# Spreading the mixing chunks of each feed-forward supertile two slots apart, and moving its input items up by four slots

## The chip, the cores and the metric

The kernel runs on the 8 cores of one Trainium2 chip. Each core computes on its own half of one of four sequences; the cores exchange nothing. The metric is the device time of the slowest core, in microseconds (us); lower is better. Each core has five engines with their own instruction streams: PE (TensorE, matrix products and transposes through the identity), DVE (VectorE), ACT (ScalarE), POOL (GpSimd) and SP (SyncE, which here only issues DMAs). They meet through semaphores alone.

## The reference

The reference is one layer of a "sandwich" network on x of shape (4, 4096, 1024): a windowed attention block and a feed-forward block, each between two layer norms and with a residual. The feed-forward block is the part that matters here:

```
x = x + layernorm(attention(layernorm(x)))            # 16 heads of 64, rotary, window 512
y = layernorm(x)                                      # "items": one 128-row tile each
y_prev = y shifted by one row (zero in front)
xr = mu_r * y + (1 - mu_r) * y_prev                   # the mixing
xk = mu_k * y + (1 - mu_k) * y_prev
r  = sigmoid(xr @ W_r.T)                              # "fr" units
k  = square(relu(xk @ W_k.T))                         # "fk" units
x  = x + layernorm(r * (k @ W_v.T))                   # "fv" units
```

## The kernel before

Attention runs tile by tile (17 query tiles of 128 rows). The feed-forward block runs on four supertiles, 0 to 3, of 512 rows each. A supertile is 24 units on PE, each one product of 8 matmuls of 128x512: eight "fk" (rows of W_k, moving operand xk, line 708), eight "fr" (line 720) and eight "fv" (line 735), in the order of `UNITS`: fk 0 to 7, fr 0 to 3, fv 0, fv 1, fr 4, fr 5, fv 2, fv 3, fr 6, fr 7, fv 4 to 7.

The order of every instruction is written out by hand, in a table of slots. All engines walk through the same slot numbers n, and on each engine whatever the table holds for slot n is issued in a fixed order of kinds. A slot is no time: it only says what stands ahead of what in one engine's queue. Supertile s begins at slot 329 + 24 s, and one unit stands in each of its 24 slots.

What prepares supertile s runs beside the units of supertile s - 1, and the feed-forward output of supertile s - 1 runs there too:

- **Items.** For each of four row tiles: a load from HBM ("ld", SP), its statistics ("stats3", DVE, lines 779 to 782), 1/std ("rstd3", ACT, lines 934 and 936), the normalization ("norm3", DVE, line 792, into one of two halves of `kqnat`), a transposition on PE ("tx", line 695) and a copy by ACT into `x2T` (line 967).
- **Differences.** Eight chunks c of y - y_prev ("dif", POOL, line 834, 128x512 bf16 each). The first waits until the fourth item is in `x2T`, and is preceded by a small copy of the last column of the former supertile (line 829).
- **Mixing.** Eight chunks ("mix", DVE), each of two scalar_tensor_tensor instructions, xk (line 813) and xr (line 815). The first fk unit of a supertile waits for all eight chunks; the semaphore is raised by chunk 7 alone.
- **Output.** "ff" (DVE, lines 849 and 852) multiplies an fv product by its r, which also frees the PSUM bank and the r buffer, and takes statistics; after two of them line 855 closes the statistics of an output tile g. Then "rstd4" (ACT, lines 934 and 936), "nb4" (POOL, line 1136), "t2" (ACT, line 1083), "ob" (POOL, line 1144, adds the residual) and the store (SP).
- **ACT** also empties the fk products (lines 973 and 977) and makes r from the fr products in three steps (lines 988, 990, 992). There are four r buffers, so r of unit u waits for ff of unit u - 4.

PE's products go to six PSUM banks in turn: each unit or transposition waits until the one six places ahead of it has been emptied. The names in the rows are those of the buffers, which are used again: `kqnat` holds normalized items, `sneg` the feed-forward output, `qEO` the r, `Pn`/`xb` the xk halves, `PT`/`xr` the xr halves.

Within a slot DVE issues norm3, then stats3, then ff, then mix; ACT the fk, then fr, then the copy of tx, then rstd3, rstd4, t2; POOL dif, then nb4, then ob. The lines that say what the chunks wait for:

```
ve.wait_ge(S["dif"], u + 1)                                   # each mixing chunk
gp.wait_ge(empty_sem("tx", 4 + 4 * sup), ...)                 # first difference: fourth item copied
if j == 0: pe.wait_ge(S["mix"], sup + 1)                      # first fk unit
```

Of the kernel before, what the change touches and what calls it, by code (L numbers as in the profile page):

```python
# [74 lines left out]
F_OFF = 329  # L75
# [2 lines left out]
          ("fv", 2), ("fv", 3), ("fr", 6), ("fr", 7), ("fv", 4), ("fv", 5), ("fv", 6), ("fv", 7)])  # L78
EARLY_SLOT = {"stats3": 54, "rstd3": 56, "norm3": 58, "tx": 60}
MASK_OFF = -3  # L80
PREP = 23
ITEM_STEP = 2
ITEM_SLOT = {"ld": -6, "stats3": -1, "rstd3": -1, "norm3": 1, "tx": 3}
MIX0 = 316
MIX0_STEP = 1
MIX_LEAD = 9

DIF0 = 191
DIF_STEP = 15
DIF_LEAD = 4  # L90
OUT_LAG = {"ff": 2, "rstd4": 2, "nb4": 2, "t2": 3, "ob": 3, "store": 7, "res": 0}
WF_SLOT = {"wfk": 303, "wfr": 310, "wfv": 321}
WF_STEP = 6
# [11 lines left out]
def slot_table():  # L105
    table = {}
    for t in range(NT):
        steps = {} if t < QT0 else {w: TS * t + off for w, off in {**MM_SLOT, **STEP_SLOT}.items()}
        steps.update(HEAD_SLOT.get(t, {}))
        if t < 3:  # L110
            steps.update({"k0": KG + t, "k1": KG + t})
        elif t == 3:
            steps.update({"q0": QG, "q1": QG})
        if t == 0:
            steps.update({"v0": V0_SLOT["3"], "v1": V0_SLOT["3"]})
        for what, n in steps.items():
            assert (what, n) not in table
            table[(what, n)] = t
    for t in range(4, 8):
        table[("mask", TS * t + MASK_OFF)] = t  # L120
    for i in range(5):
        for what, off in EARLY_SLOT.items():
            table[(what, TS * (QT0 + i) + off)] = i
    for i in range(5, 17):
        sup, o = divmod(i - 1, 4)
        for what, off in ITEM_SLOT.items():
            table[(what, F_OFF + 24 * sup - PREP + ITEM_STEP * o + off)] = i
    for c in range(8):
        table[("mix", MIX0 + MIX0_STEP * c)] = c
        for sup in range(1, 4):  # L130
            table[("mix", F_OFF + 24 * sup - MIX_LEAD + c)] = 8 * sup + c
            table[("dif", F_OFF + 24 * sup - MIX_LEAD + c - DIF_LEAD)] = 8 * sup + c
        table[("dif", DIF0 + DIF_STEP * c)] = c
    for sup in range(4):
        for i, (kind, j) in enumerate(UNITS):
            n = F_OFF + 24 * sup + i
            table[(kind, n)] = 8 * sup + j
            if kind == "fv":
                table[("ff", n + OUT_LAG["ff"])] = 8 * sup + j
                if j % 2 == 1:  # L140
                    for what in ("rstd4", "nb4", "t2", "ob", "store", "res"):
                        table[(what, n + OUT_LAG[what])] = 4 * sup + j // 2
    for what, n in WF_SLOT.items():
        for c in range(4):
            table[(what, n + WF_STEP * c)] = c
    for c in range(4):
        table[("vc", V0_SLOT[str(c)])] = c
    for i in range(24):
        table[("cast", CAST0 + CAST_STEP * i)] = i
    return table  # L150


AT = slot_table()
N_LAST = max(max(n for what, n in AT), TS * (NT - 1) + S_OFF + 15 + max(AV_LAG, OEV_LAG)) + 1

# [1108 lines left out]
```

## Time and profile before

| | |
|---|---|
| time of the slowest core, median of 3 runs | 722.7 us (722.23 to 723.15) |
| profiled execution: its span on the slowest core (core 0) | 721.0 us (the eight cores 714.4 to 721.0) |
| PE busy | 608.8 us, 84% |
| DVE busy | 552.3 us, 77% |
| ACT busy | 535.3 us, 74% |
| POOL busy | 249.0 us, 35% |
| mean granted TensorE clock, core 0 | 0.965 of full |

The span is the time from the first to the last instruction of core 0 in the profiled execution, and no other time of that execution is given; the median of the runs is 1.7 us above it, for what lies ahead of and behind the span. On core 0 the feed-forward block lies between 502.9 us and the end. "Idle" in a row stands in brackets at its end, with the instruction that ended it. A row with xN merges N instructions that follow each other, and its second number is the time from the first start to the last end. Instructions of DVE overlap a little at their ends, so the pace of a chain is read from start to start.

### The profile page before, as it was taken

The page shows a single profiled execution, that of the slowest core. Times are in us where ns is not written, and L with a number is a line of the kernel's source. Part 1 is how long each engine was busy: PE and PEld are TensorE (multiplying, and loading weights), DVE is VectorE, ACT ScalarE, POOL GpSimd, SP SyncE. Part 2 cuts the span into 40 slices and gives each one's busy share as a digit, 9 for nine tenths or more (in the row PEclk, how much of TensorE's full clock was granted, in tenths as well). Part 3 has the DMA queues.
Part 4 walks back from the last instruction along what each step waited for, and adds up shares of the span by engine and source line. Part 5 has one row for each costly group of instructions (what it writes and reads, how often), then busy time and mean ns, then how long its engine had stood idle before and what let it go on. Part 6 is the DMA issues. An engine that isn't in the chain of part 4 may idle for free.

```text
span 721.0 us, 15773 instructions; the slowest of 8 cores (714.4 to 721.0 us)
## 1 busy us (share of the span) xinstructions
PE 608.8 (84%) x4594; PEld 326.7 (45%) x4680; DVE 552.3 (77%) x1108; ACT 535.3 (74%) x1060; POOL 249.0 (35%) x219
## 2 busy tenths in 40 slices
PE   0988788988888999988988999865998798896994
PEld 0444454545555545555555455433553343343441
DVE  3573689999999989888888988989639839759234
ACT  2126779889989988988898988865894695684774
POOL 3562032242242253254245124301027437336204
PEclk9999999999999999999999999995999999899898
DMA  7999979988988989989989877899907344222304
GB/s 155 170 201 167 143 145 181 158 171 158 158 162 158 159 161 176 173 149 186 184 132 191 146 140 155 141 246 224 245 2 238 113 147 146 102 74 104 123 8 175
DMA packets 202738, 111.21 MB, mean 154 GB/s; under 512 B 181408, under 2 KB 184736, under 8 KB 202272
## 3 DMA queue, kind: packets, MB, share of 16 engines
q1 hardware_dynamic: 197536, 95.52, 61.1%
q0 software_dynamic: 5120, 14.68, 14.3%
q8 instruction: 40, 0.66, 0.4%
q14 instruction: 42, 0.34, 0.2%
HBM read 62.99 MB, written 23.59 MB: 120 GB/s over the span
## 4 chain that ended last, share of the span: by engine, by line
PE 46%; DVE 18%; issue 13%; ACT 7%; DVEq 6%; DMA 5%; POOL 3%; ACTq 2%; POOLq 0%; SPq 0%
PE PS L525 18%; PE PS L588 6%; PE PS L708 5%; PE PS L679 4%; DMA PT<-Pn 4%; PE PS L720 3%; DVE sneg L769 3%; PE PS L609 3%; DVEq L851 3%; PE PS L518 3%; ACT Pn L952 3%; PE PS L538 3%; DVE tmpAB L750 2%; DVE tmpAB L747 2%; DVE PT L815 2%
## 5 line engine op out<-in xcount | busy, mean ns | idle before, releaser
L769 DVE CUSTOM_DVE_ANT_0 sneg<-PS,mqs 128x640 f32<-128x640 f32 (+1 forms) x272 | 215.9, 814 | 52.0 <-PE PS L588 47.8
L952 ACT ACTIVATE Pn<-sneg,nm 128x640 bf16<-128x640 f32 (+1 forms) x272 | 220.7, 813 | 26.4 <-DVE nm L769 26.2
L1113 POOL TENSOR_TENSOR kqnat<-tmpAB 128x512 bf16<-128x512 f32 x74 | 94.1, 1274 | 295.5 <-DVE tmpAB L750 293.7
L525 PE MATMUL PS<-wbig,xll 128*128 128x512 bf16 x730 | 173.1, 379 | 10.7 <-DVE tmpAB L750 8.6
L588 PE MATMUL PS<-kT,qEO 128*128 128x128 bf16 (+3 forms) x646 | 111.9, 278 | 21.7 <-DVE nm L769 21.1
L525 PEld LDWEIGHTS PS<-wbig,xll 128*128 128x128 bf16 x768 | 69.4, 97 | 82.7 <-issue 11.7
L588 PEld LDWEIGHTS PS<-kT,qEO 128*128 128x128 bf16 x656 | 54.1, 99 | 64.0 <-issue 34.9
L679 PE MATMUL PS<-wout_b,oTs 128*128 128x512 bf16 x257 | 62.0, 382 | 6.0 <-DVE sneg L849 3.1
L609 PE MATMUL PS<-v_nat,PT 128*128 128x64 bf16 x1344 | 62.5, 194 | 1.3 <-DMA PT<-Pn 1.3
L747 DVE TENSOR_TENSOR tmpAB<-PS,sb_tabs 128x512 f32<-128x512 f32 x74 | 50.8, 687 | 12.6 <-PE PS L538 8.5
L609 PEld LDWEIGHTS PS<-v_nat,PT 128*128 128x128 bf16 x1344 | 53.2, 99 | 13.5 <-issue 2.9
L735 PE MATMUL PS<-wbig,xll 128*128 128x512 bf16 x250 | 57.9, 383 | 0.3
L849 DVE TENSOR_TENSOR sneg<-PS,qEO 128x512 f32<-128x512 f32 x32 | 21.9, 685 | 46.7 <-PE PS L735 37.9
L934 ACT ACTIVATE st<-st,sb_consts 128x1 f32<-128x1 f32 x70 | 20.4, 291 | 47.2 <-DVE st L907 18.3
L952 ACT ACTIVATION_READ_ACCUMULATOR Pn<-sneg,nm 128x1 f32 x272 | 51.8, 191 | 0.0
L750 DVE TENSOR_TENSOR tmpAB<-PS,sb_tabs 128x512 f32<-128x512 f32 x74 | 50.4, 681 | 0.0
L1126 POOL TENSOR_TENSOR xb<-xb,t 128x1024 f32<-128x1024 f32 x17 | 40.1, 2360 | 3.2 <-ACT t L1065 3.2
L735 PEld LDWEIGHTS PS<-wbig,xll 128*128 128x128 bf16 x256 | 25.3, 99 | 31.2 <-issue 1.7
L679 PEld LDWEIGHTS PS<-wout_b,oTs 128*128 128x128 bf16 x272 | 24.5, 97 | 32.9 <-issue 7.5
L518 PE MATMUL PS<-sb_ident,kqnat 128*128 128x128 bf16 x296 | 22.6, 219 | 17.7 <-POOL kqnat L1113 15.6
L708 PE MATMUL PS<-Pn,wbig 128*128 128x512 bf16 x126 | 30.1, 398 | 7.8 <-DVE PT L815 7.7
L708 PE MATMUL PS<-xb,wbig 128*128 128x512 bf16 x123 | 31.2, 403 | 6.3 <-DVE xr L815 5.9
(93 smaller groups left out, 940.0 us busy)
## 6 DMA issues: line engine op xcount, KB each, us to landing
xb<-x_ext SPq DMA_DIRECT2D x20, 512.0 KB, 5.1
x2spill<-xb SPq DMA_DIRECT2D x17, 512.0 KB, 2.9
wbig<-wqkv POOLq DMA_DIRECT2D x12, 512.0 KB, 24.1
wbig<-wff SPq DMA_DIRECT2D x12, 512.0 KB, 5.0
kT<-x2spill SPq DMA_DIRECT2D x9, 512.0 KB, 5.5
out<-kT SPq DMA_DIRECT2D x9, 512.0 KB, 2.9
tmpAB<-x2spill SPq DMA_DIRECT2D x8, 512.0 KB, 6.0
v_nat<-x2spill SPq DMA_DIRECT2D x7, 512.0 KB, 6.0
```

What stands on the lines that cost most here:

```text
L518: last = pe.transpose(PSb[:, col + c * 128:col + (c + 1) * 128], src[:, base + c * 128:base + (c + 1) * 128], ident[:])
L525: last = pe.matmul(PSf[:, col:col + 512], xlt_part(t, c * 128, 128), wslice(base, c, lo, 512), start=(c == 0), stop=(c == 7))
L588: last = pe.matmul(PSf[:, col:col + nb * 128], qq[:, qc:qc + 128], kT[:, kc:kc + nb * 128], start=True, stop=True)
L609: last = pe.matmul(PSf[:, col:col + 64], PT[:, pc:pc + 128], v_nat[:, vc:vc + 64], start=(kb == first_kb), stop=(kb == 4))
L679: last = pe.matmul(PSf[:, col:col + 512], oTs[:, c * 128:(c + 1) * 128], wout_b[:, c * 1024 + h * 512:c * 1024 + h * 512 + 512], start=(c ...
L708: last = pe.matmul(PSf[:, col:col + 512], wslice(1, c, j * 128, 128), xk_half[sup % 2][:, c * 512:c * 512 + 512], start=(c == 0), stop=(c ...
L735: last = pe.matmul(PSf[:, col:col + 512], kaT[:, c * 512 + o * 128:c * 512 + o * 128 + 128], wslice(2, c, h * 512, 512), start=(c == 0), s ...
L747: ve.tensor_tensor(bass.AP(tmpAB, toff, [[2048, 128], [64, 8], [32, 2], [1, 32]]), bass.AP(PS, base, [[4096, 128], [64, 8], [32, 2], [1, 3 ...
L750: ve.tensor_tensor(bass.AP(tmpAB, 1024 + toff, [[2048, 128], [64, 8], [32, 2], [1, 32]]), bass.AP(PS, base + 32, [[4096, 128], [64, 8], [- ...
L769: ve.tensor_tensor_reduce(out=sneg[:, dst + lo:dst + 640], in0=PSf[:, col + lo:col + 640], in1=mqs[:, mcol + lo:mcol + 640], scale=-0.125, ...
L952: sc.activation(Pn[:, dst + lo:dst + 640], sneg[:, src + lo:src + 640], AF.Exp, bias=nm[:, hc:hc + 1], scale=-1.0, accum_out=rs[:, hc:hc + ...
L1113: gp.tensor_tensor(dst[:, (i % 2) * 512:(i % 2) * 512 + 512], tmpA[:, toff:toff + 512], tmpB[:, toff:toff + 512], ALU.add).then_inc(S["nat ...
```

## The change

Three tables of slots are changed; no instruction is added, removed or altered in itself.

- The eight mixing chunks stood in the eight consecutive slots -9 to -2, counted from the first slot of their own supertile. Now they stand at -11, -10, -8, -7, -5, -4, -2, -1 for supertile 1, and at -15, -13, -11, -9, -7, -5, -3, -1 for supertiles 2 and 3.
- The difference of a chunk stood four slots ahead of its mixing; now it stands two slots ahead.
- The items of supertiles 2 and 3 (load, statistics, 1/std, normalization, transposition) stand four slots earlier. Their transpositions stood at slots 3, 5, 7, 9 of the supertile before and now stand at 0, 2, 4, 6. Items of supertile 1 stay.

```
-PREP = 23
+PREP = {1: 23, 2: 27, 3: 27}
-MIX_LEAD = 9
+MIX_AT = {1: (-11, -10, -8, -7, -5, -4, -2, -1), 2: (-15, -13, -11, -9, -7, -5, -3, -1),
+          3: (-15, -13, -11, -9, -7, -5, -3, -1)}
+DIF_AHEAD = 2
-DIF_LEAD = 4
...
-            table[(what, F_OFF + 24 * sup - PREP + ITEM_STEP * o + off)] = i
+            table[(what, F_OFF + 24 * sup - PREP[sup] + ITEM_STEP * o + off)] = i
...
-            table[("mix", F_OFF + 24 * sup - MIX_LEAD + c)] = 8 * sup + c
-            table[("dif", F_OFF + 24 * sup - MIX_LEAD + c - DIF_LEAD)] = 8 * sup + c
+            table[("mix", F_OFF + 24 * sup + MIX_AT[sup][c])] = 8 * sup + c
+            table[("dif", F_OFF + 24 * sup + MIX_AT[sup][c] - DIF_AHEAD)] = 8 * sup + c
```

The changed file has one line more near its top, so every line number in it is one higher than in the file before (813 becomes 814, and so on).

**First place: DVE, from the last attention output (`onat`) in supertile 0.** Before, two ff (of fv 0 and fv 1) stand ahead of mixing chunk 0 of supertile 1:

```order
L874 TENSOR_TENSOR onat<-PS,rl 128x512
L849 TENSOR_TENSOR sneg<-PS,qEO 128x512
L852 BN_STATS st<-sneg 128x6
L849 TENSOR_TENSOR sneg<-PS,qEO 128x512
L852 BN_STATS st<-sneg 128x6
L855 BN_AGGR st<-st 128x2
L813 SCALAR_TENSOR_TENSOR Pn<-PT,sb_mus,x2T 128x512
L815 SCALAR_TENSOR_TENSOR PT<-PT,sb_mus,x2T 128x512
```

Now:

```order
L875 TENSOR_TENSOR onat<-PS,rl 128x512
L814 SCALAR_TENSOR_TENSOR Pn<-PT,sb_mus,x2T 128x512
L816 SCALAR_TENSOR_TENSOR PT<-PT,sb_mus,x2T 128x512
L850 TENSOR_TENSOR sneg<-PS,qEO 128x512
L853 BN_STATS st<-sneg 128x6
L814 SCALAR_TENSOR_TENSOR Pn<-PT,sb_mus,x2T 128x512
L816 SCALAR_TENSOR_TENSOR PT<-PT,sb_mus,x2T 128x512
L850 TENSOR_TENSOR sneg<-PS,qEO 128x512
L853 BN_STATS st<-sneg 128x6
L856 BN_AGGR st<-st 128x2
```

Chunk 0 now stands ahead of the ff of fv 0, and chunk 1 between the two ff.

**Second place: DVE, around chunk 7 of supertile 1.** Before, chunk 7 is followed by the statistics of an attention tile (L905, L907), the ff of fv 5, and only then by the statistics of the first item of supertile 2:

```order
L849 TENSOR_TENSOR sneg<-PS,qEO 128x512
L852 BN_STATS st<-sneg 128x6
L813 SCALAR_TENSOR_TENSOR Pn<-PT,sb_mus,x2T 128x512
L815 SCALAR_TENSOR_TENSOR PT<-PT,sb_mus,x2T 128x512
L905 BN_STATS st<-t 128x6
L907 BN_AGGR st<-st 128x2
L849 TENSOR_TENSOR sneg<-PS,qEO 128x512
L852 BN_STATS st<-sneg 128x6
L855 BN_AGGR st<-st 128x2
L779 BN_STATS st<-tmpAB 128x6
L780 BN_STATS st<-tmpAB 128x6
L782 BN_AGGR st<-st 128x2
```

Now, from the normalization of that first item to chunk 7 (the last two rows):

```order
L793 TENSOR_SCALAR kqnat<-tmpAB,st 128x1024
L780 BN_STATS st<-xb 128x6
L781 BN_STATS st<-xb 128x6
L783 BN_AGGR st<-st 128x2
L850 TENSOR_TENSOR sneg<-PS,qEO 128x512
L853 BN_STATS st<-sneg 128x6
L814 SCALAR_TENSOR_TENSOR Pn<-PT,sb_mus,x2T 128x512
L816 SCALAR_TENSOR_TENSOR PT<-PT,sb_mus,x2T 128x512
L906 BN_STATS st<-t 128x6
L908 BN_AGGR st<-st 128x2
L850 TENSOR_TENSOR sneg<-PS,qEO 128x512
L853 BN_STATS st<-sneg 128x6
L856 BN_AGGR st<-st 128x2
L814 SCALAR_TENSOR_TENSOR Pn<-PT,sb_mus,x2T 128x512
L816 SCALAR_TENSOR_TENSOR PT<-PT,sb_mus,x2T 128x512
```

The statistics and the normalization of the next supertile's first item, the statistics of its second, the attention statistics and the ff of fv 5 have come to stand ahead of chunk 7. The same holds (without the attention statistics) ahead of chunk 7 of supertile 2; ahead of chunk 7 of supertile 3, which has no items behind it, only the ff of fv 5.

**Third place: POOL, differences of supertile 2.** Before, six differences stand ahead of the first ob (L1144):

```order
L829 COPY x2T<-x2T 128x8
L834 TENSOR_TENSOR xr<-x2T 128x512 x5
L1136 TENSOR_SCALAR st<-st 128x1
L834 TENSOR_TENSOR xr<-x2T 128x512
L1144 TENSOR_TENSOR v_nat<-v_nat,sneg 128x1024
L834 TENSOR_TENSOR xr<-x2T 128x512 x2
```

Now five do, and the last one stands behind the second ob:

```order
L830 COPY x2T<-x2T 128x8
L835 TENSOR_TENSOR xr<-x2T 128x512 x5
L1137 TENSOR_SCALAR st<-st 128x1
L1145 TENSOR_TENSOR v_nat<-v_nat,sneg 128x1024
L835 TENSOR_TENSOR xr<-x2T 128x512 x2
L1137 TENSOR_SCALAR st<-st 128x1
L1145 TENSOR_TENSOR v_nat<-v_nat,sneg 128x1024
L835 TENSOR_TENSOR xr<-x2T 128x512
```

Supertile 3 is the same. For supertile 1 the first ob stands behind the fourth difference and the second behind the seventh. On PE only the transpositions move (each two units earlier, the first now ahead of fk 0), on ACT their copies and the rstd3, on SP the loads of items by a few places.

## Rows read from the trace of the kernel before

**Rows 1.** Waits after 540 us on core 0: who waited, for whom, us, times, longest

```profile
PE PS L708 <- DVE PT L815: 7.7, 2, 5.8
PE PS L708 <- DVE xr L815: 5.9, 1, 5.9
PE PS L679 <- DVE sneg L849: 3.1, 1, 3.1
PE PS L695 <- DVE kqnat L792: 3.0, 2, 2.2
```

**Rows 2.** Timeline of PE, supertiles 0 to 3: start, us, instruction, idle before

```profile
562.92 7.07 PE L708 MATMUL PS<-Pn,wbig 128*128 128x512 bf16 x32 [1.86 <-DVE PT L815]
...
615.51 9.15 PE L708 MATMUL PS<-xb,wbig 128*128 128x512 bf16 x31 [5.90 <-DVE xr L815]
...
666.78 16.02 PE L708 MATMUL PS<-Pn,wbig 128*128 128x512 bf16 x63 [5.80 <-DVE PT L815]
```

**Rows 3.** Granted clock (PEclk) of core 0 right behind the second wait

```profile
616.00:620.00 4.00, 4.00 (x12) 1.36 (x11) 3.73 (x8) 1.26 (x4) 0.27 (x1) 0.53 0.07 25
```

**Rows 4.** Timeline of DVE, second half of supertile 0

```profile
533.47 0.69 DVE L849 TENSOR_TENSOR sneg<-PS,qEO 128x512 f32<-128x512 f32 x1 [2.62 <-PE PS L735]
...
538.46 2.77 DVE L813 SCALAR_TENSOR_TENSOR Pn<-PT,sb_mus,x2T 128x512 bf16<-128x512 bf16 x1 [1.57 <-POOL PT L834]
...
555.91 0.75 DVE L813 SCALAR_TENSOR_TENSOR Pn<-PT,sb_mus,x2T 128x512 bf16<-128x512 bf16 x1
556.58 0.75 DVE L815 SCALAR_TENSOR_TENSOR PT<-PT,sb_mus,x2T 128x512 bf16<-128x512 bf16 x1
...
562.59 0.68 DVE L905 BATCH_NORM_STATS2 st<-t 128x6 f32<-128x512 f32 x1
563.51 0.69 DVE L849 TENSOR_TENSOR sneg<-PS,qEO 128x512 f32<-128x512 f32 x1
```

**Rows 5.** Timeline of DVE, supertile 1

```profile
565.18 0.67 DVE L779 BATCH_NORM_STATS2 st<-tmpAB 128x6 f32<-128x512 f32 x1
...
566.75 0.69 DVE L849 TENSOR_TENSOR sneg<-PS,qEO 128x512 f32<-128x512 f32 x1
...
569.85 2.17 DVE L792 TENSOR_SCALAR kqnat<-tmpAB,st 128x1024 bf16<-128x1024 f32 x1
...
574.43 0.81 DVE L792 TENSOR_SCALAR kqnat<-xb,st 128x1024 bf16<-128x1024 f32 x1 [0.93 <-ACT st L936]
...
590.87 0.69 DVE L849 TENSOR_TENSOR sneg<-PS,qEO 128x512 f32<-128x512 f32 x1 [6.86 <-PE PS L735]
...
594.31 0.82 DVE L813 SCALAR_TENSOR_TENSOR xb<-xr,sb_mus,x2T 128x512 bf16<-128x512 bf16 x1
...
601.51 0.68 DVE L849 TENSOR_TENSOR sneg<-PS,qEO 128x512 f32<-128x512 f32 x1
```

**Rows 6.** Timeline of POOL

```profile
537.32 1.04 POOL L834 TENSOR_TENSOR PT<-x2T 128x512 bf16<-128x512 bf16 x1 [3.73 <-issue]
538.32 2.36 POOL L1126 TENSOR_TENSOR xb<-xb,t 128x1024 f32<-128x1024 f32 x1
540.63 5.83 POOL L834 TENSOR_TENSOR PT<-x2T 128x512 bf16<-128x512 bf16 x4
...
592.54 6.38 POOL L834 TENSOR_TENSOR xr<-x2T 128x512 bf16<-128x512 bf16 x5 [0.21 <-PE PS L735]
...
601.14 2.66 POOL L1144 TENSOR_TENSOR v_nat<-v_nat,sneg 128x1024 f32<-128x1024 f32 x1
```

**Rows 7.** Timeline of ACT, supertiles 1 and 2

```profile
571.71 1.23 ACT L1065 ACTIVATE t<-t,st 128x1024 f32<-128x1024 f32 x1
...
619.18 0.58 ACT L973 ACTIVATE PS<-PS 128x512 f32<-128x512 f32 x1 [1.50 <-PE PS L708]
...
632.80 1.02 ACT L967 ACTIVATE x2T<-PS 128x1024 bf16<-128x1024 bf16 x1
633.71 0.29 ACT L934 ACTIVATE st<-st,sb_consts 128x1 f32<-128x1 f32 x1
```

## What the change does to the time: the prediction

> **What bounds the kernel now.** I read the page first, then the waits of the feed-forward half, then the timelines of PE, DVE, POOL and ACT there. PE is the busiest engine over the whole span, but the change touches only supertiles 1 to 3, so what counts is what PE waits for in that half. The waits say it [rows 1]: PE stood 7.7 + 5.9 = 13.6 us before fk products (L708) because the last mixing instruction (L815) had not ended, 3.1 us before an attention product for a PSUM bank that an ff frees (L849), and 3.0 us before transpositions for a normalization (L792). All end on DVE. The three long waits stand at the starts of supertiles 1, 2 and 3, which I call S1 = 562.92, S2 = 615.51 and S3 = 666.78 [rows 2]. From S3 to the end PE has 54.2 us of products and tail. So the time is S1, plus two periods (52.6 and 51.3), plus a tail that has no items and no mixing in it. At each start the end of chunk 7 on DVE releases PE. The question is therefore when chunk 7 ends, and that is a matter of how much stands ahead of it in DVE's queue.
>
> A wait also costs clock. Behind the 5.90 us of idle time the granted clock is 0.53 of full (the 1.2 GHz level) [rows 3], and 31 matmuls take 9.15 us, where 32 take 7.07 us behind the 1.86 us of idle time [rows 2]: about 2.3 us.
>
> **Durations used.** An ff is two instructions of 0.69, so 1.38; with the closing row it is 565.18 - 563.51 = 1.67, so a pair is 3.05 [rows 4, 5]. Statistics of an item: 566.75 - 565.18 = 1.57 [rows 5]. Attention statistics (L905, L907): 563.51 - 562.59 = 0.92 [rows 4]. A normalization 0.81, of which about 0.73 holds up the queue, but 2.17 when it meets a large POOL instruction [rows 5]. A mixing instruction alone: 556.58 - 555.91 = 0.67 [rows 4]. Beside a difference on POOL both engines go at 5.83 / 4 = 1.46 per instruction, where the difference alone took 1.04 [rows 6]; and the one that met POOL's 2.36 us addition took 2.77 [rows 4, 6].
>
> **Term A, the start of supertile 1.** Chunk 0 cannot start before its difference, which POOL starts at 537.32 [rows 6]; its slot relative to supertile 1 has not moved. Before, the ff of fv 0 and fv 1 ran from 533.47, inside DVE's wait for that difference, and chunk 0 started at 538.46 [rows 4]. Now chunk 0 stands ahead of both ff, so they wait with it and are done behind 538.46. What is new between 538.46 and the end of chunk 7:
> - the two ff, 3.05; attention statistics, 0.92; statistics, normalization and statistics of the next items, 1.57 + 0.73 + 1.57 = 3.87; ff of fv 5, 1.67. Sum 9.5 us.
> - a wait for difference 4, which now stands behind the first ob on POOL. That ob comes after ff, r, rstd4, nb4 and t2 in turn; I reckon the difference done 1.2 us after DVE wants it. +1.2.
> - the mixing itself gets cheaper. From 538.46 to 562.59 before, less the ff of fv 2, 3, 4 (4.43) and one attention statistic (0.60), the 16 instructions took 19.1 us. Now chunk 0 costs the same 2.7 + 1.46 = 4.1, chunk 1 about 1.5, chunk 4 (its first instruction beside difference 5) 1.46 + 0.67 = 2.1, and the other five 1.34 each, since POOL is waiting for ACT or runs beside ff: 14.4. That is -4.7.
>
> A = 9.5 + 1.2 - 4.7 = +6.0: S1 near 568.9. The mixing is the uncertain part: from 16 x 0.67 = 10.7 to the 19.1 of before, so A lies between +2.3 and +10.7; I take the middle value because two of eight chunks meet POOL for certain. Delaying those ff also holds PE: fv 3 needs fv 0's bank and would stand some 3 us, and the product that waited 3.1 us before [rows 1] no longer does. PE ends fv 7 near 560 to 562 either way, some 7 us ahead of chunk 7, so neither decides.
>
> **Term B, supertile 1 to supertile 2 (52.6 us before).** The items moved up should let mixing start early. PE issues fk 0 at S1, now behind a long wait and so at the low clock; ACT took up fk 0 3.67 us after such a start (615.51 to 619.18) [rows 2, 7]. The copy of the fourth item now stands behind fk 6 on ACT. In supertile 2 ACT ran from 619.18 to 633.71 without a gap through seven fk, two copies, four rstd and two t2: 14.5 us [rows 7]. Now it is four copies (0.91 each, 632.80 to 633.71) and three rstd (0.6 each), and in supertile 1 also the attention apply (L1065, 1.2 [rows 7]): 14.5 + 1.8 - 0.6 + 1.2 = 16.9. So the copy ends at S1 + 20.6, and with the POOL copy and difference 0 (about 1.6) chunk 0 starts at S1 + 22.2, where it was 594.31 - 562.92 = 31.4. That is 9 us earlier. But chunks 0 to 2 run beside differences, as they did before in 601.51 - 594.31 = 7.2 us [rows 5]; I take 6.8, so the ff of fv 0 starts at S1 + 29.0, although fv 0 is done near 590.87 - 562.92 - 3.0 (waits [rows 1]) + 1.7 (clock) = 26.6. From there to the end of chunk 7:
> - six ff, 9.15; chunks 3 to 7, one of ten instructions contended, 7.5; the items' 3.87. Sum 20.5.
> - a wait for difference 5, which now stands behind the first ob. Before, that ob ended at 601.14 + 2.66 = 603.80 [rows 6], 9.5 us after the ff of fv 1 (ended 594.31), 1.5 of it behind a difference that no longer stands there. So difference 5 ends up to 8.0 + 1.05 = 9.0 behind that ff, in which DVE has 2.68 + 3.05 = 5.7 of work: a wait of up to 3.3. I take 2.0.
>
> 22.2 + 6.8 + 20.5 + 2.0 = 51.5, and PE follows 0.25 later: 51.7, against 52.6. B = -0.9. What the earlier start gives (DVE's idle time ahead of 590.87 was 6.86 us [rows 5]) is eaten by 3.87 + 1.67 = 5.5 us that have been put ahead of chunk 7. The 3.0 us of waits for a normalization are gone, but PE still arrives 6 us early and waits.
>
> Bounds of B: no contention and no wait for difference 5, -2.4 (ff at 26.6), -0.8, -2.0, together -5.2; on the other side the mixing as contended as before (16.4 instead of 14.3), the full wait of 3.3 and a normalization of 2.17 instead of 0.73, +2.1 + 1.3 + 1.4 = +4.8.
>
> **Term C, supertile 2 to supertile 3 (51.3 us before).** The same without L1065: chunk 0 at S2 + 21.0, ff at 27.8, then 20.5, and 3.0 for difference 5, since the r of fr 5 that ACT must first make is now paced by PE: 51.6. C = +0.3. The same bounds.
>
> **Term D, the tail.** Supertile 3 has neither items nor mixing behind it; PE's idle time ahead of it stays near 6 us, so the low clock behind it stays too. 54.2 us, 0. The moved loads have slack of several us in every supertile.
>
> Sum: 6.0 - 0.9 + 0.3 = +5.4, a span of 726.4; with the 1.7 us by which the median lies above the profiled span, 728.1 us.
>
> By the Trainium skill (SBUF — State Buffer, section "Who interferes with whom") VectorE instructions with two SBUF inputs and GpSimd's share one port pair, and the loser "fully blocks" for the whole instruction. By that rule a mixing instruction and a difference cost 0.67 + 1.04 = 1.71 a pair, and some thirteen pairs would add 3.3 us; the row says 1.46 [rows 6], while the instruction of 2.77 us agrees with the rule. The sum above goes by the rows.
>
> **The rivals.**
> - *The early start pays.* POOL and DVE collide little, chunk 2 is done before fv 0, and difference 5 is ready in time. It decides once chunk 0 starts about 4 us or more ahead of fv 0 and its neighbours go at 0.67. Then B is near -5 and C near -5: 728.1 - 5.2 - 5.0 = 717.9, faster. For it: DVE has 6.86 us of idle time there. Against it: the differences all become free at one moment, the fourth copy, so they must meet the chunks right behind it, as at 594.31.
> - *Difference 0 comes earlier.* The 3.73 us before it have no releaser [rows 6], and DVE ran the two ff in that time. If DVE's work caused them, they go, since DVE is idle there now: A falls to 2.3, time 724.4. Against it: from 592.54 on differences ran beside the ff of fv 1 without such a gap [rows 5, 6].
> - *More collisions.* ob and differences now fall on the normalizations and on more mixing: B and C each +2 or more, 732.
> - *A shift without effect.* DVE's total work is the bound and its order is not: a time within 722.7 +- 1.4. Against it: DVE is idle for 6.86 us in a supertile, so order matters.
>
> **How the numbers follow.** My forecast, 728.1, has 0.60 (its own range 725 to 731); the early start 0.10; difference 0 early 0.10; more collisions 0.13; no effect 0.07. About 0.2%, or 1.4 us, is what a measurement can tell from none. Difference 0 early is still slower, at +0.24%, but its half could fall within 0.2%: faster 0.10, same 0.08, slower 0.82. For 8 in 10 the range leaves out most of the early start and the far end of the collisions: 721.8 to 732.5.
>
> **What would show it.** In the new trace: DVE idle until about 538.4 with no ff before chunk 0; S1 near 569 with PE idle 6 us or more ahead of it and at the low clock behind it; no PE wait for a normalization; chunk 0 of supertile 2 starting 22 us behind S1; a DVE wait for POOL ahead of chunk 5; PE still idle about 6 us at S2 and S3; a tail of 54 us. It would be wrong if PE's idle time at S2 and S3 fell below 3 us, or if S1 stayed within 3 us of 562.9.

## The result, and the profile after

The changed kernel takes 725.86 us (median of 7 runs, 724.44 to 727.18), the kernel before 723.15 (median of 7 runs beside it). The ratio is 1.0045 [1.0033, 1.0058]: 3.3 us slower, 2.4 to 4.2. One of the seven runs of the kernel before (755.25 us) was slow with a lower granted clock on part of the chip, and the ratio leaves it out. I had predicted 728.1 us, 5.4 slower. The direction was right, and so was what releases PE at the start of each supertile. The total lies within the forecast's own range, 725 to 731, but partly by luck: of its four terms one was 3.2 us too high, and two others were 1.0 and 0.85 us too low.

I cut the feed-forward half of every profile into four stretches, by rows that each core has: D0 is the start of difference 0 of supertile 1 on POOL, S1, S2 and S3 are the starts of fk 0 of supertiles 1, 2 and 3 on PE. The table has medians over the eight cores; "difference" and "predicted" are against the kernel before. In these two profiles a stretch differs by at most 0.7 us from core to core.

| us | D0 to S1 | S1 to S2 | S2 to S3 | S3 to end | sum |
|---|---|---|---|---|---|
| before | 25.60 | 52.60 | 51.04 | 53.83 | 183.07 |
| after | 32.60 | 52.55 | 48.15 | 53.54 | 186.84 |
| difference | +7.00 | -0.05 | -2.89 | -0.29 | +3.77 |
| predicted (terms A, B, C, D) | +6.0 | -0.9 | +0.3 | 0 | +5.4 |

So all of the loss lies ahead of supertile 1, nothing was gained in the next period, and nearly 3 us came back in the last one, where I had none.

The page of the profile, slowest core (7), shows less work on DVE than before (552.3 us on core 0, 552.8 on core 7) and a longer span:

```profile
span 723.0 us, 15859 instructions; the slowest of 8 cores (718.1 to 723.0 us)
PE 618.0 (85%) x4680; PEld 327.7 (45%) x4680; DVE 540.8 (75%) x1108; ACT 536.2 (74%) x1060; POOL 244.6 (34%) x219
```

DVE lost some 12 us of busy time and the kernel became slower all the same, so the sum of DVE's work does not set the time. Of the 12 us, 8.7 are in the mixing instructions (69.7 us before, 61.0 now), which meet fewer of POOL's.

The waits of the same core from 540 us on (who waited, for whom, us, times, longest) answer to [rows 1]:

```profile
DVE Pn L814 <- POOL PT L835: 13.3, 4, 8.4
PE PS L709 <- DVE PT L816: 11.2, 2, 7.8
DVE xb L814 <- POOL xr L835: 10.5, 2, 8.4
...
PE PS L709 <- DVE xr L816: 5.8, 1, 5.8
...
PE PS L736 <- DVE sneg L850: 2.8, 1, 2.8
...
PE PS L696 <- DVE kqnat L793: 0.9, 3, 0.4
```

PE's waits for the mixing grew from 13.6 to 17.0 us. Its waits for normalizations shrank from 3.0 to 0.9, and the 3.1 us for the bank of an attention product became 2.8 us at fv 3. DVE's waits for POOL, 23.8 us from 540 on, are mostly the idle time ahead of the first chunk of supertiles 2 and 3 (8.38 and 8.39).

The timeline of PE on core 7 (start, us, instruction, idle before) answers to [rows 2]:

```profile
541.94 2.65 PE L736 MATMUL PS<-wbig,xll 128*128 128x512 bf16 x8 [2.83 <-DVE sneg L850]
...
568.44 6.17 PE L709 MATMUL PS<-Pn,wbig 128*128 128x512 bf16 x16 [7.83 <-DVE PT L816]
...
621.02 5.49 PE L709 MATMUL PS<-xb,wbig 128*128 128x512 bf16 x16 [5.80 <-DVE xr L816]
...
669.25 15.63 PE L709 MATMUL PS<-Pn,wbig 128*128 128x512 bf16 x64 [3.41 <-DVE PT L816]
```

The wait at S1 rose from 1.86 to 7.83 us, the one at S2 stayed (5.90 to 5.80), the one at S3 fell from 5.80 to 3.41. Behind each of them PE is at the 1.2 GHz level for a while: 16 matmuls took 6.17 and 5.49 us, where 16 take 3.62 us later. The windows (start:end, length, then busy us and counts of PE, PEld, DVE, ACT and POOL, PEclk, DMA share, GB/s) give the granted clock, to be set beside [rows 3]:

```profile
569.00:572.00 3.00, 3.00 (x9) 1.03 (x7) 2.81 (x6) 0.00 (x0) 0.05 (x1) 0.50 0.00 1
621.00:624.00 3.00, 2.98 (x8) 1.05 (x9) 2.80 (x6) 0.00 (x0) 0.00 (x0) 0.50 0.60 239
625.00:626.00 1.00, 1.00 (x6) 0.47 (x5) 0.84 (x3) 0.85 (x3) 0.00 (x0) 1.00 0.00 0
```

The timeline of DVE ahead of S1 answers to [rows 4, 5]:

```profile
537.00 2.75 DVE L814 SCALAR_TENSOR_TENSOR Pn<-PT,sb_mus,x2T 128x512 bf16<-128x512 bf16 x1 [7.62 <-POOL PT L835]
...
541.12 0.68 DVE L850 TENSOR_TENSOR sneg<-PS,qEO 128x512 f32<-128x512 f32 x1
...
553.66 1.44 DVE L814 SCALAR_TENSOR_TENSOR Pn<-PT,sb_mus,x2T 128x512 bf16<-128x512 bf16 x1 [2.01 <-POOL PT L835]
...
559.07 0.80 DVE L793 TENSOR_SCALAR kqnat<-tmpAB,st 128x1024 bf16<-128x1024 f32 x1
559.78 0.69 DVE L780 BATCH_NORM_STATS2 st<-xb 128x6 f32<-128x512 f32 x1
...
565.13 0.69 DVE L850 TENSOR_TENSOR sneg<-PS,qEO 128x512 f32<-128x512 f32 x1
...
566.80 0.73 DVE L814 SCALAR_TENSOR_TENSOR Pn<-PT,sb_mus,x2T 128x512 bf16<-128x512 bf16 x1
567.45 0.75 DVE L816 SCALAR_TENSOR_TENSOR PT<-PT,sb_mus,x2T 128x512 bf16<-128x512 bf16 x1
```

Three things are to be seen. DVE stands idle for 7.62 us, the ff of fv 0 waits behind chunk 0 until 541.12, which is 5.3 us behind the start of difference 0 (before, at 533.47 on core 0, it was 3.9 us ahead of it), and the second statistics (559.78) and the ff of fv 5 (565.13) stand between the first chunk and the last. PE starts fk 0 at 568.44, some 0.25 us behind the end of the last mixing instruction (567.45 + 0.75).

The same engine in the two periods that follow, from the first chunk through the wait for POOL to chunk 7:

```profile
590.89 1.44 DVE L814 SCALAR_TENSOR_TENSOR xb<-xr,sb_mus,x2T 128x512 bf16<-128x512 bf16 x1 [8.38 <-POOL xr L835]
...
597.92 0.68 DVE L850 TENSOR_TENSOR sneg<-PS,qEO 128x512 f32<-128x512 f32 x1
...
608.85 1.45 DVE L814 SCALAR_TENSOR_TENSOR xb<-xr,sb_mus,x2T 128x512 bf16<-128x512 bf16 x1 [2.13 <-POOL xr L835]
...
613.66 0.81 DVE L793 TENSOR_SCALAR kqnat<-xb,st 128x1024 bf16<-128x1024 f32 x1
...
619.38 0.73 DVE L814 SCALAR_TENSOR_TENSOR xb<-xr,sb_mus,x2T 128x512 bf16<-128x512 bf16 x1
...
642.34 1.44 DVE L814 SCALAR_TENSOR_TENSOR Pn<-PT,sb_mus,x2T 128x512 bf16<-128x512 bf16 x1 [8.39 <-POOL PT L835]
...
649.37 0.68 DVE L850 TENSOR_TENSOR sneg<-PS,qEO 128x512 f32<-128x512 f32 x1
...
660.34 1.44 DVE L814 SCALAR_TENSOR_TENSOR Pn<-PT,sb_mus,x2T 128x512 bf16<-128x512 bf16 x1 [2.17 <-POOL PT L835]
...
667.57 0.75 DVE L814 SCALAR_TENSOR_TENSOR Pn<-PT,sb_mus,x2T 128x512 bf16<-128x512 bf16 x1 [0.75 <-POOL PT L835]
```

From the ff of fv 0 to the start of chunk 7 it is 619.38 - 597.92 = 21.5 us in the first of them and 667.57 - 649.37 = 18.2 in the second. Between 661 and 668 there is no row of L780, L781, L783 or L793: supertile 3 has no items behind it.

POOL in supertile 0, answering to [rows 6]:

```profile
531.90 0.22 POOL L830 COPY x2T<-x2T 128x8 bf16<-128x8 bf16 x1 [7.28 <-ACT x2T L968]
535.86 1.04 POOL L835 TENSOR_TENSOR PT<-x2T 128x512 bf16<-128x512 bf16 x1 [3.74 <-issue]
...
550.20 2.36 POOL L1145 TENSOR_TENSOR kT<-kT,sneg 128x1024 f32<-128x1024 f32 x1 [1.55 <-ACT sneg L1084]
552.52 2.03 POOL L835 TENSOR_TENSOR PT<-x2T 128x512 bf16<-128x512 bf16 x2
```

The gap ahead of difference 0 is still there, with DVE idle. Difference 4 starts at 552.52, right behind the ob; its chunk starts at 553.66.

### The profile page after: what moved, and what is told of

It is laid out like the page before. It is cut to its first block, busy times and chain, and to the rows that moved or that the text cites. A ratio compares the mean times of both kernels' runs of the same rounds, so it can differ in the third digit from the quotient of the medians.

```text
span 723.0 us, 15859 instructions; the slowest of 8 cores (718.1 to 723.0 us)
## 1 busy us (share of the span) xinstructions
PE 618.0 (85%) x4680; PEld 327.7 (45%) x4680; DVE 540.8 (75%) x1108; ACT 536.2 (74%) x1060; POOL 244.6 (34%) x219
## 4 chain that ended last, share of the span: by engine, by line
PE 54%; DVE 13%; issue 11%; ACT 7%; DVEq 5%; DMA 4%; POOL 3%; ACTq 2%; POOLq 0%; SPq 0%
PE PS L526 20%; PE PS L709 7%; PE PS L589 6%; PE PS L721 5%; PE PS L680 5%; PE PS L610 3%; DVE sneg L770 3%; PE PS L519 3%; DMA PT<-Pn 3%; PE PS L736 2%; PE PS L539 2%; ACT Pn L953 2%; DVE tmpAB L751 2%; DVE tmpAB L748 2%; DVEq L782 2%
## 5 line engine op out<-in xcount | busy, mean ns | idle before, releaser
L526 PE MATMUL PS<-wbig,xll 128*128 128x512 bf16 x768 | 181.0, 379 | 6.3 <-DVE tmpAB L751 4.0
L589 PE MATMUL PS<-kT,qEO 128*128 128x128 bf16 (+3 forms) x656 | 113.8, 279 | 21.0 <-DVE nm L770 20.8
L680 PE MATMUL PS<-wout_b,oTs 128*128 128x512 bf16 x272 | 64.2, 378 | 0.9
L736 PE MATMUL PS<-wbig,xll 128*128 128x512 bf16 x256 | 58.3, 382 | 2.8 <-DVE sneg L850 2.8
L935 ACT ACTIVATE st<-st,sb_consts 128x1 f32<-128x1 f32 x70 | 20.5, 293 | 48.1 <-DVE st L908 16.9
L709 PE MATMUL PS<-Pn,wbig 128*128 128x512 bf16 x128 | 32.6, 418 | 11.2 <-DVE PT L816 11.2
```

The costliest lines, as they stand in the source:

```text
L526: last = pe.matmul(PSf[:, col:col + 512], xlt_part(t, c * 128, 128), wslice(base, c, lo, 512), start=(c == 0), stop=(c == 7))
L589: last = pe.matmul(PSf[:, col:col + nb * 128], qq[:, qc:qc + 128], kT[:, kc:kc + nb * 128], start=True, stop=True)
L680: last = pe.matmul(PSf[:, col:col + 512], oTs[:, c * 128:(c + 1) * 128], wout_b[:, c * 1024 + h * 512:c * 1024 + h * 512 + 512], start=(c ...
L709: last = pe.matmul(PSf[:, col:col + 512], wslice(1, c, j * 128, 128), xk_half[sup % 2][:, c * 512:c * 512 + 512], start=(c == 0), stop=(c ...
L736: last = pe.matmul(PSf[:, col:col + 512], kaT[:, c * 512 + o * 128:c * 512 + o * 128 + 128], wslice(2, c, h * 512, 512), start=(c == 0), s ...
```

## The experiments

My theory after this comparison: PE is released by chunk 7, and what stands ahead of it in DVE's queue sets the time. The items moved up cost where they stand ahead of chunk 7 (supertiles 1 and 2) and pay where there are none (supertile 3); the spread alone only delays the ff. The rivals: the spread brings what was gained in the last period; the waits for POOL, not DVE's own work, hold chunk 7; DVE's ff caused the gap ahead of difference 0. All experiments are edits of the changed kernel, and their line numbers differ a little. Each table row has the same four stretches as above, and PE's idle time ahead of S1, S2 and S3.

| us | D0 to S1 | S1 to S2 | S2 to S3 | S3 to end | sum | idle at S1, S2, S3 | ratio to before |
|---|---|---|---|---|---|---|---|
| before | 25.60 | 52.60 | 51.04 | 53.83 | 183.07 | 2.04, 5.89, 5.97 | |
| after | 32.60 | 52.55 | 48.15 | 53.54 | 186.84 | 7.82, 5.80, 3.41 | 1.0045 [1.0033, 1.0058] |
| items only | 30.75 | 54.01 | 48.01 | 53.76 | 186.53 | 3.80, 4.15, 3.05 | 1.0055 [1.0034, 1.0076] |
| spread only | 31.58 | 57.01 | 55.34 | 54.80 | 198.73 | 8.12, 6.28, 6.28 | 1.0241 [1.0168, 1.0315] |
| supertile 1 as before | 30.75 | 52.84 | 48.66 | 53.77 | 186.02 | 3.80, 5.80, 3.42 | 1.0045 [1.0029, 1.0062] |
| differences ahead of ob | 32.60 | 52.09 | 47.71 | 53.77 | 186.17 | 7.83, 5.76, 2.96 | 1.0035 [1.0023, 1.0048] |
| chunk 7 ahead of the items | 32.61 | 49.75 | 47.29 | 52.09 | 181.74 | 7.83, 0, 0 | 0.9979 [0.9959, 1.0000] |
| the same, supertile 1 too | 25.60 | 59.53 | 47.29 | 52.08 | 184.50 | 2.09, 0, 0 | 1.0004 [0.9992, 1.0017] |
| copy first | 32.62 | 52.55 | 48.17 | 53.68 | 187.02 | 7.83, 5.80, 3.41 | 1.0003 [0.9986, 1.0020] |

### Items only, spread only

```
 e1: PREP as changed; mixing of all supertiles at -9 to -2, differences four slots ahead (as before)
 e2: PREP = 23 for all (as before); mixing and differences as changed
```

> Only the items of supertiles 2 and 3 are moved up by four slots; mixing and differences stand as before. Four stretches are read on every core: from difference 0 of supertile 1 (D0) to S1, S1 to S2, S2 to S3, S3 to the end. Before they are 25.7, 52.6, 51.0, 53.8 us (medians of the cores), with the change 32.6, 52.55, 48.1, 53.5. My theory (the end of chunk 7 is set by what stands ahead of it in DVE's queue): 3.87 us of item work ahead of chunk 7 make D0 to S1 29.6; S1 to S2 near 51, because the differences are done before the mixing and collide less; S2 to S3 near 47.5, since nothing of the items stands ahead of chunk 7 there. Sum -1.3 us, ratio about 0.998. Rival (the spread chunks are what brings the gain between S2 and S3): S2 to S3 stays near 51 and the kernel is 2 to 4 us slower than before.

> Only mixing chunks and differences are moved, items of all supertiles stay. My theory: D0 to S1 is 6.95 - 3.87 above before, 28.8; in the other two, chunks 0 to 2 stand ahead of the ff of fv 0 although their differences are not there until about 30 us behind the start, so those ff and PE's banks wait: S1 to S2 near 57, S2 to S3 near 56. Sum about +12 us, ratio 1.017. Rival (spreading alone is harmless, the cost of the change is all in the items): each stretch within 1 us of before.

The items alone reproduce nearly the whole change: 48.01 us in the last period, where the change has 48.15, and a loss ahead of S1. The spread alone gains nowhere and is 2.4% slower (1.7 to 3.2; three of its four runs lie at 736.1 to 736.9 us, 2.0% above before, one at 745.5). So the gain of the last period comes from the items, and the rival that gives it to the spread falls. Both expectations also had misses. The items alone were to make S1 to S2 near 51 us and took 54.01, and the spread alone was to make D0 to S1 28.8 and took 31.58.

Why the spread alone costs behind S1 is in the timeline of DVE (core 0), with PE's start of the period at 568.01:

```profile
598.64 1.44 DVE L817 SCALAR_TENSOR_TENSOR xb<-xr,sb_mus,x2T 128x512 bf16<-128x512 bf16 x1 [9.68 <-POOL xr L838]
...
605.67 0.68 DVE L853 TENSOR_TENSOR sneg<-PS,qEO 128x512 f32<-128x512 f32 x1
```

The first chunk starts 30.6 us behind S1, as late as before (31.4), since the items are late; but three chunks now stand ahead of the ff of fv 0, which starts 37.7 us behind S1, where it was 590.87 - 562.92 = 28.0 before [rows 2, 5]. An early slot does not make a chunk early, it makes what is behind it late.

Ahead of S1 the spread alone met POOL in a place where the changed kernel does not. DVE and POOL of core 2:

```profile
555.02 1.52 DVE L817 SCALAR_TENSOR_TENSOR Pn<-PT,sb_mus,x2T 128x512 bf16<-128x512 bf16 x1
556.47 2.83 DVE L819 SCALAR_TENSOR_TENSOR PT<-PT,sb_mus,x2T 128x512 bf16<-128x512 bf16 x1
```

```profile
556.10 2.65 POOL L1148 TENSOR_TENSOR kT<-kT,sneg 128x1024 f32<-128x1024 f32 x1
```

This is chunk 5, first beside a difference and then beside an ob. The next row of DVE starts at 559.22, so the chunk took 4.2 us where it takes 1.34 alone: 2.9 us more, about the miss of 2.8. In the changed kernel the statistics of an item stand ahead of it, and its two instructions (557.16 and 557.80) took 0.73 and 0.74 us.

The items alone lost 5.15 us ahead of S1, more than the 3.87 us of their work. The rest is collisions. DVE and POOL of core 1, each a timeline:

```profile
561.57 2.83 DVE L819 SCALAR_TENSOR_TENSOR PT<-PT,sb_mus,x2T 128x512 bf16<-128x512 bf16 x1
...
577.41 2.96 DVE L796 TENSOR_SCALAR kqnat<-tmpAB,st 128x1024 bf16<-128x1024 f32 x1
```

```profile
561.18 2.67 POOL L1148 TENSOR_TENSOR kT<-kT,sneg 128x1024 f32<-128x1024 f32 x1 [2.86 <-ACT sneg L1087]
...
577.47 2.35 POOL L1148 TENSOR_TENSOR kT<-kT,sneg 128x1024 f32<-128x1024 f32 x1 [4.02 <-ACT sneg L1087]
```

A mixing instruction of 0.67 us and a normalization of 0.81 took 2.83 and 2.96 us, each beside an ob. The first stands ahead of chunk 7 and costs 2.1 us more than alone. Before, chunk 7 itself met that ob and lost 0.7 us, so 1.4 are new, about the missing 1.3. The second delays a transposition, for which PE waited 1.38 us. The 54.01 us of the period behind S1 have the same two causes: on this core the ff of fv 0 started 27.7 us behind S1, as early as before (28.0), but from there to fk 0 it was 26.4 us instead of 24.6, with the work of the items and a normalization of 2.83 us (616.06) ahead of chunk 7.

### Supertile 1 mixed as before

```
-MIX_AT = {1: (-11, -10, -8, -7, -5, -4, -2, -1), ...
+MIX_AT = {1: (-9, -8, -7, -6, -5, -4, -3, -2), ...      # and its differences four slots ahead
```

> The changed kernel, with mixing and differences of supertile 1 back at their old slots. My theory: D0 to S1 keeps only the 3.87 us of items, 29.6; the other stretches as with the change, 52.5, 48.1, 53.5. Sum +0.6 us against before, ratio 1.001. Rival (the loss ahead of S1 is made by the items colliding with POOL, not by the order of chunks and ff): D0 to S1 stays at 32 or more.

D0 to S1 is 30.75 us, the same as with the items alone and 1.15 above the expected 29.6; the collision told above explains it. Putting supertile 1 back thus takes away 1.85 of the 7.0 us of term A. The 7.0 cannot be shared out, though: the items alone cost 5.15 us, the new places alone 5.98, and both together 7.0, less than the sum of 11.1, since each alone has a collision with an ob that both together do not have. PE's idle time ahead of S1 is 3.80 us instead of 7.82, but this is not all a gain: on core 1 it stood 2.76 us for a normalization just before, where the changed kernel stood 0.75. The later periods give back 0.3 and 0.5 us, and the ratio cannot tell this kernel from the changed one: 0.8 us of the sum is about what a comparison can show.

### Differences ahead of ob

```
+DIF_AT = {2: (-17, -16, -15, -14, -13, -12, -11, -10), 3: the same}   # all eight in a row, ahead of the ob
```

> The changed kernel, with all eight differences of supertiles 2 and 3 in consecutive slots ahead of the first ob on POOL (slots -17 to -10). This takes away DVE's waits for differences 5 and 7 (2.1 us between S1 and S2, 2.9 us between S2 and S3), and lets three more differences run beside the mixing (about 0.8 us each where they meet). My theory: S1 to S2 near 52.0, S2 to S3 near 46.8, D0 to S1 unchanged at 32.6: 1.8 us faster than the changed kernel, ratio to before 1.002. Rival (collisions eat all of it): both stretches as with the change or longer.

The waits for differences 5 and 7 are gone, but the periods shrank by 0.46 and 0.44 us only. With all eight differences in a row, the third chunk runs beside one too: 1.45 us from start to start instead of 0.66, so 1.6 us for its two instructions. Most of the 2.1 us of waiting was turned into contention. Of the gain that I had expected, 1.8 us, only 0.7 is in the sum, and the ratio, 1.0035, cannot be told from the 1.0045 of the changed kernel. The rival that POOL's lateness holds chunk 7 is worth less than half a microsecond a period.

### Chunk 7 ahead of the items

```
+MIX_AT = {2: (-15, -13, -11, -9, -8, -7, -6, -5), 3: the same}        # and differences as in the last experiment
```

> The kernel of the experiment with all differences ahead of the first ob, and in addition chunks 4 to 7 of supertiles 2 and 3 moved up to slots -8 to -5 (chunks 1 and 2 stay two apart), so that neither items nor the ff of fv 4 and fv 5 stand ahead of chunk 7. Supertile 1 is as in the changed kernel. Stretches of that earlier experiment: D0 to S1 32.6, S1 to S2 52.1, S2 to S3 47.7, S3 to the end 53.8 us. My theory (order ahead of chunk 7 on DVE is the bound): 3.87 + 3.05 = 6.9 us go from ahead of chunk 7 of supertile 2, more than PE's 5.8 us of idle time, so S1 to S2 becomes PE's own 45.5 to 47; S2 to S3 becomes 43.5 to 46 (no idle time and no low clock); the end 51.5, without the low clock. Sum near 175, some 8 us below before (183.1), ratio 0.989. Rival (ACT, with some 40 us of work in a supertile, becomes the bound, or the spreading itself carried the gain): S1 to S2 and S2 to S3 fall by less than 3 us each.

This is the fastest version: 721.36 us, 0.9979 [0.9959, 1.0000], which is just at the edge of what can be told from the kernel before. Against the last experiment, S1 to S2 fell by 2.3 us, the last period by 0.4, the tail by 1.7. PE no longer waits for the mixing at S2 and S3. The sum is 5.1 us below that of the changed kernel, but 181.74 where I had expected 175, and both periods fell by less than 3 us, which was to be the sign of the rival. The timeline of PE (core 4) shows where the rest went:

```profile
619.58 1.01 PE L699 MATMUL PS<-sb_ident,kqnat 128*128 128x128 bf16 x8 [3.05 <-DVE kqnat L796]
620.38 4.90 PE L712 MATMUL PS<-xb,wbig 128*128 128x512 bf16 x15
...
627.54 3.61 PE L712 MATMUL PS<-xb,wbig 128*128 128x512 bf16 x16 [1.59 <-DVE sneg L853]
667.67 13.98 PE L712 MATMUL PS<-Pn,wbig 128*128 128x512 bf16 x63
```

The transposition of the next supertile's first item stands ahead of fk 0, and its normalization now stands behind chunk 7 on DVE: PE waits 3.05 us for it, and then for an ff that has been pushed back in its turn. The wait was moved from one DVE instruction to the next. The rival had named ACT as the new bound. ACT makes the 1/std that this normalization waits for, but it had stood idle for DVE's statistics before it (ACT and DVE of core 4):

```profile
617.78 0.29 ACT L938 ACTIVATE st<-st,sb_consts 128x1 f32<-128x1 f32 x1 [1.30 <-DVE st L786]
```

```profile
618.62 0.81 DVE L796 TENSOR_SCALAR kqnat<-xb,st 128x1024 bf16<-128x1024 f32 x1 [0.93 <-ACT st L940]
```

So the limit is still the order on DVE: statistics, 1/std and normalization of the first item start only behind chunk 7. The last row of PE's timeline above prices the clock: 64 fk matmuls behind no idle time take 13.98 us (one is missing from the count of the row), 15.63 behind the 3.41 us of the changed kernel. That is the 1.7 us of the tail.

### The same, supertile 1 too

```
-PREP = {1: 23, 2: 27, 3: 27}
+PREP = {1: 23, 2: 24, 3: 27}
+MIX_AT = {1: as before, 2: (-13, -12, -11, -9, -8, -7, -6, -5), 3: as in the last experiment}
+DIF_AT = {1: as before, 2: (-16, -15, -14, -13, -12, -11, -10, -9), 3: as in the last experiment}
```

> As the previous one, and supertile 1 back at its old slots, with the items of supertile 2 only one slot earlier than before (so that they stand behind chunk 7 of supertile 1), mixing of supertile 2 from slot -13. My theory: D0 to S1 is again 25.6, as before; S1 to S2 near 46 because of PE's small waits for items and no low clock; the rest as in the previous one. Sum near 167, 15 us below before, ratio 0.979. Rival: what is saved ahead of S1 comes back as a wait for items or for ACT behind it, and S1 to S2 is 50 or more.

The 7.0 us ahead of S1 are saved to the last tenth (25.60), and all of it is lost behind S1: the period took 59.53 us (58.2 to 60.2 from core to core), where I had expected 46, so the sum is 184.50 and not 167. What the rival said came true. Rows of DVE, POOL and PE of core 5, with S1 at 561.84:

```profile
578.06 2.59 DVE L796 TENSOR_SCALAR kqnat<-tmpAB,st 128x1024 bf16<-128x1024 f32 x1 [4.71 <-ACT st L940]
...
594.59 1.44 DVE L817 SCALAR_TENSOR_TENSOR xb<-xr,sb_mus,x2T 128x512 bf16<-128x512 bf16 x1 [10.73 <-POOL xr L838]
```

```profile
593.03 0.22 POOL L833 COPY x2T<-x2T 128x8 bf16<-128x8 bf16 x1 [12.94 <-ACT x2T L971]
```

```profile
580.79 1.01 PE L699 MATMUL PS<-sb_ident,kqnat 128*128 128x128 bf16 x8 [4.12 <-DVE kqnat L796]
...
615.52 1.89 PE L739 MATMUL PS<-wbig,xll 128*128 128x512 bf16 x8 [2.62 <-DVE sneg L853]
621.12 1.01 PE L699 MATMUL PS<-sb_ident,kqnat 128*128 128x128 bf16 x8 [3.71 <-DVE kqnat L796]
```

With the items late again, DVE waits 4.71 us for a 1/std that stands in ACT's queue, PE waits 4.12 us for that normalization, and the first chunk starts 32.8 us behind S1 instead of 22.5. The three early chunks then stand ahead of the ff, as in the spread alone. So what the items cost ahead of S1 buys an early mixing behind S1, and putting them back gives nothing: the ratio to the kernel before is 1.0004 [0.9992, 1.0017].

### The small copy first

```
 POOL, difference 0 of supertile 1:
-    wait for the fourth item; copy of the last column (L830); drain; difference 0
+    copy of the last column; drain; wait for the fourth item; difference 0
```

> The changed kernel, with POOL's small copy of the last column (L829 before) and its drain issued ahead of the wait for the fourth item in supertile 1, so that the 3.73 us in front of difference 0, which no releaser explains, can pass while POOL waits anyway. Read: the time from the last x2T copy on ACT to difference 0, before and changed kernel 4.2 us. If the gap belongs to the copy or to what follows a first copy: it falls to about 0.4 and the kernel is 3.5 us faster than the changed one (ratio to before 0.9995). If the gap belongs to the first instruction behind the wait (difference 0 itself): it stays, ratio 1.0045.

The gap went. POOL of core 0:

```profile
526.96 0.22 POOL L829 COPY x2T<-x2T 128x8 bf16<-128x8 bf16 x1
534.60 1.04 POOL L838 TENSOR_TENSOR PT<-x2T 128x512 bf16<-128x512 bf16 x1 [7.42 <-ACT x2T L971]
```

ACT's copy of the fourth item started at 533.09 and took 1.01 us, so difference 0 starts 0.5 us behind its end. In the changed kernel the two starts lie 535.86 - 530.70 = 5.2 us apart, here 1.5. The stretches behind D0 did not change (32.62, 52.55, 48.17), so the whole gain lies ahead of D0: the ratio to the kernel before is 1.0003 [0.9986, 1.0020], against 1.0045 [1.0033, 1.0058] for the changed kernel. The difference, about 3 us, is close to the 3.7 of the gap. The gap therefore goes with the first copy and its drain, and not with DVE's work, which was two ff in it before and nothing in the changed kernel. Whether it still passes unseen inside POOL's wait of 7.42 us, no row shows. No run shows either whether this gain and that of the early chunk 7 add up.

## Why the prediction was right, and where it was not

**What bounds the kernel.** Right. In the changed kernel and in the experiments that left chunk 7 late, fk 0 started some 0.25 us behind its end, and the table moves with what stands ahead of it.

**Term A, +6.0, measured +7.0.** Right in its parts, with one mis-sized. The mixing took 14.6 us (from 537.00 to 568.11, less 16.5 of other work and waiting), 14.4 predicted. The wait for difference 4 was 2.01 us, not 1.2. PE stood 2.83 us at fv 3 ("some 3"). The sum adds the work put ahead of chunk 7 as if each part had its price by itself. For the change as a whole this held, but the experiments show that it does not hold for its parts: 5.15 and 5.98 us alone, 7.0 together.

**Term B, -0.9, measured -0.05.** The first chunk started at 590.89 - 568.44 = 22.45 us behind S1 (22.2 predicted), the ff of fv 0 at 29.5 (29.0), and from there to fk 0 it was 23.1 (22.75 with the 0.25 of PE). The wait for difference 5 was 2.13 us (2.0). Three errors of a few tenths, all in one direction.

**Term C, +0.3, measured -2.9.** This is the step that failed: "The same without L1065 ... then 20.5". The 20.5 holds the 3.87 us of the items of the next supertile, and behind supertile 3 there are none. The section on the change, ahead of the prediction, says so itself; the term did not use it. The start of the mixing (21.3 for 21.0), the ff of fv 0 (28.35 for 27.8) and the waits for POOL (2.17 + 0.75 for 3.0) were near; from that ff to fk 0 it was 669.25 - 649.37 = 19.9 us, where the sum said 20.5 + 3.0 + 0.25 = 23.75. The difference is the 3.87. This is read from the timeline; no run moves the items of supertile 3 alone. Without the 3.87 the term would have been -3.6 and the forecast 724.2. The true 725.86 lies 1.6 above that, since A and B were 1.0 and 0.85 too low. So the error of C was in part hidden by errors the other way. For the same reason one of the signs named in advance failed: PE's idle time at S3 is 3.4 us and not some 6, close to the 3 us below which I had called the prediction wrong.

**Term D, 0, measured -0.3.** The wait at S3 fell, and with it the time at the low clock: 15.63 us for the 64 matmuls, 16.02 before [rows 2]. The price of the low clock in the prediction, 2.3 us, was a little high: in its row of 31 matmuls one is missing from the count, and 9.15 - 7.07 = 2.1.

**The rivals.** The early start did not pay by itself (its time, with B and C at -5, should read 718.7, not 717.9): chunk 0 did start 4 us ahead of fv 0, but its neighbours went at 1.45 us, as they had done before. Difference 0 did not come earlier; the gap stayed at 3.74 us on every core with DVE idle. Of more collisions there was no sign. The normalizations of the changed kernel, grouped by line (count, shortest, median and longest in ns, first and last start), read

```profile
L793 DVE TENSOR_SCALAR kqnat<-tmpAB,st x8: 796/810/812, 507.0 to 627.7; 128x1024 bf16<-128x1024 f32 x8
```

so not one of these eight met an operation of POOL, where one took 2.17 us before [rows 5]. Collisions with an ob did come in the version with the items alone and in the one with the spread alone; with both changes together those two are not there. Order mattered: the spread alone and the early chunk 7 hold the same instructions and lie 17 us apart in the sum. So the fourth rival falls too.

## What to carry over

When an engine's last instruction of a chain releases the bounding engine, list what stands ahead of it in the queue, stage by stage, and do it for each stage anew: here the last one lacked what the others prepare. Moving the feeding work earlier buys the next stage and is paid in this one; here it paid only in the one period whose end had no such work of its own. Taking one wait away brings up the next instruction of the same queue, so order them by who waits for each: here the normalization that stands ahead of fk 0 came right behind chunk 7.

## What the runs showed of the hardware

POOL's copy of 128x8 elements was followed by 3.74 us without a visible cause on all eight cores, the first time that it runs (supertile 1); behind the same copy in supertile 2 it is 0.2 us (589.33 and 0.22 to 589.75). Issued in time that was idle anyway (526.96, with difference 0 at 534.60), it costs nothing. What POOL does in those 3.74 us no run here shows.

DVE's two-input instructions beside POOL's show two prices: 1.45 us from start to start instead of 0.67 beside a difference of 128x512, and up to 2.83 us beside an operation of 128x1024, some 0.55 us behind whose end they end (POOL 561.18 + 2.67 = 563.85, DVE 561.57 + 2.83 = 564.40). The normalization, with one large input, was held in the same way (2.96 us instead of 0.81).

By the Trainium skill (SBUF — State Buffer, section "Who interferes with whom") the loser of the shared port is blocked for the whole of the other's instruction. The rows beside an operation of 128x1024 agree with that. Those beside a difference do not quite: a pair by that rule would take 0.67 + 1.04 = 1.71 us, and took 1.45.
